# Cross-attention and a 64-expert FFN: order of the routing steps, buffer rings, and one TensorE wait

## The edit

The entries' places are computed one slot earlier, behind the scores and interleaved with the residual, after five steps alone; TensorE's order within a slot and ScalarE's publish move with them. The raw w1 ring has six buffers instead of three, the raw w2 ring five instead of two, the lists ten instead of eight, and the gathered rows four instead of three, the fourth in the memory of the blanks, which GpSimd clears behind its last entries. Lists are loaded with a partition's rows side by side. In the expert stretch the w2 casts and subtractions come last in a unit, and the second gate-up block waits for the first h of the unit before instead of all three.

```diff
-RAW1, LISTS, XGS = 3, 8, 3
+RAW1, RAW2, FRONT, LISTS, XGS = 6, 5, 5, 10, 4
-        raw2 = two("raw2_", [P, 2, D])
-        xg = [sb(f"xg{i}", [P, 3, D]) for i in range(XGS)]
+        xg = [sb(f"xg{i}", [P, 3, D]) for i in range(XGS - 1)]
+        xg.append(blank[:].rearrange("p n c -> p (n c)")[:, 0:3 * D].bitcast(F32).rearrange("p (t d) -> p t d", t=3))
+        raw1 += [sb(f"raw1_{i}", [P, DK * 2 * F]) for i in range(3, RAW1)]
+        raw2 += [sb(f"raw2_{i}", [P, 2, D]) for i in range(2, RAW2)]
...
-                rows = table[bass.ds(at, u.rows), :].rearrange("(t p) c -> p t c", p=u.m)
+                rows = table[bass.ds(at, u.rows), :].rearrange("(p t) c -> p t c", p=u.m)
...
             load_w1(Unit(0))
             load_w1(Unit(1))
             load_w2(Unit(0))
-            load_w1(Unit(2))
-            load_w2(Unit(1))
+            for n in range(2, FRONT):
+                load_w1(Unit(n))
+                load_w2(Unit(n - 1))
             for i in range(4):
                 sp.wait_ge(tabled[i], B // 4 * ENTERS * 16)
-            for n in range(4):
+            for n in range(5):
                 load_list(Unit(n))
+            for n in range(FRONT, RAW1):
+                load_w1(Unit(n))
+            for n in range(FRONT - 1, RAW2):
+                load_w2(Unit(n))
             for r in range(STATIC):
-                if r + 4 == STATIC:
+                if r + RAW1 == STATIC:
                     sp.wait_ge(c_plan, PLAN)
-                early_stage(load_list, r + 4)
+                early_stage(load_list, r + 5)
                 if r > 0:
-                    early_stage(load_w1, r + 2)
-                early_stage(load_w2, r + 1) if r > 0 else None
+                    early_stage(load_w1, r + RAW1 - 1)
+                    early_stage(load_w2, r + RAW2 - 1)
...
# GpSimd, behind the entries
-            pool.wait_ge(const_pool, CONSTS)
-            gather(Unit(0))
-            gather(Unit(1))
+            nc.gpsimd.memset(xg[XGS - 1], 0.0).then_inc(const_pool, 1)
+            pool.wait_ge(const_pool, CONSTS + 1)
+            for n in range(XGS - 1):
+                gather(Unit(n))
             for r in range(STATIC + 2):
-                early_stage(gather, r + 2)
+                early_stage(gather, r + XGS - 1)
                 stage(scatter, r - 2)
...
# VectorE, attention
             def slot(s):
                 Chain.start_again(dve)
-                if s.n == TOTALS_AT + 1:
-                    dve.wait_ge(plan_ps, 1)
-                    turns(place_entries(s - 4), replaceable(), ranks(), remap())
-                else:
-                    going = [scales(s)]
-                    batches(s, (4, lambda b: going.append(place_entries(b))), (3, lambda b: going.append(top(b))),
-                            (-2, lambda b: going.append(norm(b))))
-                    turns(*going)
+                going = [scales(s)]
+                batches(s, (3, lambda b: going.append(top(b))), (-2, lambda b: going.append(norm(b))))
+                turns(*going)
+                taking_turns(s, (4, count_tokens))
                 taking_turns(s, (0, score))
                 if s.n == 0:
                     constants()
-                taking_turns(s, (1, resid))
-                taking_turns(s, (4, count_tokens))
+                if s.n == TOTALS_AT:
+                    dve.wait_ge(plan_ps, 1)
+                    turns(place_entries(s - 3), replaceable(), ranks(), remap())
+                else:
+                    going = []
+                    batches(s, (3, lambda b: going.append(place_entries(b))))
+                    for chain in going:
+                        for _ in range(AHEAD):   # AHEAD = 5
+                            next(chain)
+                    batches(s, (1, lambda b: going.append(resid(b))))
+                    turns(*going)
...
# VectorE, experts (ScalarE's w2_high moves in the same way, behind h_high)
-                stage(w2_low, r)
                 stage(h_rest, r)
                 stage(h_low, r)
+                stage(w2_low, r)
...
# ScalarE, attention
-                batches(s, (2, norm_x1), (3, exps), (-1, norm_x), (2, copy_xn2T), (0, exp_scores), (-1, copy_xnT), (4, publish))
+                batches(s, (2, norm_x1), (3, exps), (-1, norm_x), (2, copy_xn2T), (4, publish), (0, exp_scores), (-1, copy_xnT))
...
# TensorE
-                batches(s, (1, turn_probs), (0, scores), (1, readout), (2, turn_xn2), (-1, turn_xn), (2, logits), (3, places))
+                batches(s, (1, turn_probs), (0, scores), (3, places))
                 if s.n == TOTALS_AT:
                     totals()
-                batches(s, (4, spread))
+                batches(s, (2, turn_xn2), (4, spread), (1, readout), (2, logits), (-1, turn_xn))
...
                 if m == 0:
                     wait(pe, silu_s, u.n * 2)
+                elif m == 1:
+                    wait(pe, h_s, u.n * 3 - 2)
                 else:
                     wait(pe, h_s, u.n * 3)
```

More of the change, by code:

```diff
@@ L220, in program @@
         prow = sb("prow", [1, 2 * E + 2 * MAX_OVER + 1], I32)
-        raw1 = [sb(f"raw1_{i}", [P, DK * 2 * F]) for i in range(RAW1)]
+        raw1 = [sb(f"raw1_{i}", [P, DK * 2 * F]) for i in range(3)]
         raw2 = two("raw2_", [P, 2, D])
@@ L288, in program @@
         plan_ps = sem("plan_ps"); c_plan = sem("c_plan")
-        w1_in = [sem(f"w1_in{i}") for i in range(RAW1)]; w2_in = sem2("w2_in")
+        w1_in = [sem(f"w1_in{i}") for i in range(RAW1)]; w2_in = sems("w2_in", RAW2)
         list_in = [sem(f"list_in{i}") for i in range(LISTS)]
@@ L487, in load_w2 @@
             def load_w2(u):
-                split_wait(sp, w2l_s, u.units_freed(2))
+                split_wait(sp, w2l_s, u.units_freed(RAW2))
                 e = weights_of(u)
-                sp.dma_start(raw2[u.on(2)][:, 0, :], w2a[bass.ds(e, 1)].rearrange("a p f -> (a p) f")).then_inc(w2_in[u.on(2)], 16)
-                sp.dma_start(raw2[u.on(2)][0:FR, 1, :], w2b[bass.ds(e, 1)].rearrange("a p f -> (a p) f")).then_inc(w2_in[u.on(2)], 16)
+                sp.dma_start(raw2[u.on(RAW2)][:, 0, :], w2a[bass.ds(e, 1)].rearrange("a p f -> (a p) f")).then_inc(w2_in[u.on(RAW2)], 16)
+                sp.dma_start(raw2[u.on(RAW2)][0:FR, 1, :], w2b[bass.ds(e, 1)].rearrange("a p f -> (a p) f")).then_inc(w2_in[u.on(RAW2)], 16)
             load_w1(Unit(0))
@@ L521, in _ @@
             split_wait(sp, w1_in[LAST.on(RAW1)], (overs + LAST.turn(RAW1) + 1) * 16 * W1_PARTS)
-            split_wait(sp, w2_in[LAST.on(2)], (overs + LAST.turn(2) + 1) * 32)
+            split_wait(sp, w2_in[LAST.on(RAW2)], (overs + LAST.turn(RAW2) + 1) * 32)
             split_wait(sp, gathered[LAST.on(XGS)][0], (overs + LAST.turn_of_tile(XGS, 0) + 1) * 16)
@@ L579, in _ @@
             nc.gpsimd.memset(of_expert[:], 0.0).then_inc(const_pool, 1)
-            for i in range(XGS):
+            for i in range(XGS - 1):
                 nc.gpsimd.memset(xg[i][:], 0.0).then_inc(const_pool, 1)
@@ L915, in w2_low @@
                 b = u.on(2)
-                v.tensor_tensor(w2l[b][:], raw2[b][:, 0, :], w2h[b][:, 0, :].bitcast(F32), ALU.subtract)
-                v.tensor_tensor(w2h[b][FR:P, 1, :], raw2[b][0:FR, 1, :], w2h[b][0:FR, 1, :].bitcast(F32),
+                v.tensor_tensor(w2l[b][:], raw2[u.on(RAW2)][:, 0, :], w2h[b][:, 0, :].bitcast(F32), ALU.subtract)
+                v.tensor_tensor(w2h[b][FR:P, 1, :], raw2[u.on(RAW2)][0:FR, 1, :], w2h[b][0:FR, 1, :].bitcast(F32),
                                 ALU.subtract).then_inc(w2l_s, 1)
@@ L926, in _ @@
                 early_stage(x_low, r + 1, (2,))
-                stage(w2_low, r)
                 stage(h_rest, r)
                 stage(h_low, r)
+                stage(w2_low, r)
             def late(u):
                 h_gate(u)
-                w2_low(u)
                 h_rest(u)
                 h_low(u)
+                w2_low(u)
             def next_over(u):
@@ L1054, in w2_high @@
             def w2_high(u):
-                act.wait_ge(w2_in[u.on(2)], (u.turn(2) + 1) * 32)
+                act.wait_ge(w2_in[u.on(RAW2)], (u.turn(RAW2) + 1) * 32)
                 wait(act, y_ps, u.tiles_freed(2))
                 b = u.on(2)
-                a.copy(w2h[b][:, 0, :], raw2[b][:, 0, :])
-                a.copy(w2h[b][0:FR, 1, :], raw2[b][0:FR, 1, :]).then_inc(w2h_s, 1)
+                a.copy(w2h[b][:, 0, :], raw2[u.on(RAW2)][:, 0, :])
+                a.copy(w2h[b][0:FR, 1, :], raw2[u.on(RAW2)][0:FR, 1, :]).then_inc(w2h_s, 1)
             w1_high(Unit(0))
@@ L1067, in _ @@
                 early_stage(x_high, r + 1, (2,))
-                stage(w2_high, r)
                 stage(silu_rest, r)
                 stage(h_high, r)
+                stage(w2_high, r)
                 stage(y_out, r - 1)
@@ L1075, in late @@
                 silu_gate(u)
-                w2_high(u)
                 silu_rest(u)
                 h_high(u)
+                w2_high(u)
                 y_out(u)
@@ L1262 @@
 DVE_CONSTS = 13 + len(CAP_STEPS)
```

(3 more changed lines are left out.)

## What the kernel has to compute

```python
x = x + xattn(layernorm(x), ctx, mask)        # x [16,112,512], ctx [16,375,512]
# the FFN, on h = layernorm(x) as 1792 tokens of 512
probs = softmax(h @ gate_weight.T)            # 64 experts
top_val, top_idx = top_k(probs, 8); top_val /= clip(top_val.sum(-1), 1e-12)
# experts that are only in someone's last four choices and are similar (>= 0.5)
# to one of someone's first four are mapped to it
rerouted = mapping[top_idx]; rerouted[:, :4] = top_idx[:, :4]
gate, up = split(ragged_dot(h[tok], gate_up_proj[e].T), 2)   # F = 192
y = ragged_dot(silu(gate) * up, down_proj[e].T)
x = x + zeros.at[tok].add(y * w)
```

## Baseline

| | before |
|---|---|
| median of 3 runs | 803.65 us (803.39 to 803.84) |
| profiled execution, own time | 804.16 us |
| span of the profiled execution | 802.4 us |
| PE / DVE / ACT / POOL busy | 672.9 / 542.2 / 450.2 / 515.1 us |
| mean granted TensorE clock | 0.939 |
| DMA moved | 189.93 MB, mean 237 GB/s |

### Its profile

The page is one execution under the profiler, slowest core; times in us unless marked ns, Lnnn a source line. Parts: engine busy times, 40 slices in busy tenths (PEclk is TensorE's granted clock), DMA queues, the critical chain, the costliest instruction groups (busy, mean ns, idle before and its releaser), DMA issues. The chain is left out here.

```text
span 802.4 us, 15215 instructions
## 1 busy us (share of the span) xinstructions
PE 672.9 (84%) x4278; PEld 557.7 (69%) x4278; DVE 542.2 (68%) x1213; ACT 450.2 (56%) x891; POOL 515.1 (64%) x461
## 2 busy tenths in 40 slices
PE   4999999630699999999998998989899998999740
PEld 2555665420589999888988888878787887878630
DVE  5599998761376666776677777776767767677611
ACT  3445544310366666667766766757666675757520
POOL 6047777776738877887766666676657666666431
PEclk9999999755699999999999999999999999999965
DMA  8999998414659999999999999999999999999476
GB/s 306 356 331 321 339 345 292 139 45 127 184 157 222 243 248 228 246 238 258 237 278 258 270 243 248 249 240 260 234 248 237 245 242 247 233 232 255 104 126 159
DMA packets 107557, 189.93 MB, mean 237 GB/s; under 512 B 33521, under 2 KB 35441, under 8 KB 106065
## 3 DMA queue, kind: packets, MB, share of 16 engines
q1 hardware_dynamic: 74274, 125.61, 50.5%
q0 software_dynamic: 33200, 63.35, 37.7%
HBM read 143.40 MB, written 56.24 MB: 249 GB/s over the span
## 5 line engine op out<-in xcount | busy, mean ns | idle before, releaser
L1223 PE MATMUL bank<-xh,w1h 128*128 128x256 f32 (+7 forms) x768 | 228.7, 298 | 22.6 <-DVE h L887 22.4
L1225 PE MATMUL bank<-xh,w1l 128*128 128x256 f32 (+7 forms) x768 | 219.8, 286 | 0.0
L1224 PE MATMUL bank<-xl,w1h 128*128 128x256 f32 (+7 forms) x768 | 219.7, 286 | 0.0
L608 POOL DMA_INDIRECT xg<-normed_tokens,list x145 | 159.2, 1098 | 62.6 <-issue 55.8
L1223 PEld LDWEIGHTS bank<-xh,w1h 128*128 128x128 f32 x768 | 146.9, 191 | 28.5 <-issue 28.2
L617 POOL DMA_INDIRECT out_rows<-ys,list x73 | 116.7, 1599 | 72.9 <-ACT ys L1040 60.4
L903 DVE TENSOR_TENSOR xl<-bank,xh 128x448 fp32r<-128x448 f32 (+3 forms) x145 | 84.3, 616 | 116.5 <-ACT xh L1047 115.5
L592 POOL DMA_INDIRECT list_table<-token,slot x112 | 111.5, 996 | 69.1 <-ACT token L1001 35.2
L617 POOL DMA_INDIRECT second_sum<-ys,list x70 | 111.2, 1589 | 64.5 <-ACT ys L1040 43.5
L1224 PEld LDWEIGHTS bank<-xl,w1h 128*128 128x128 f32 x768 | 147.2, 192 | 0.1
L1225 PEld LDWEIGHTS bank<-xh,w1l 128*128 128x128 f32 x768 | 146.8, 191 | 0.0
(11 more groups left out here) (204 smaller groups left out, 1082.1 us busy)
## 6 DMA issues: line engine op xcount, KB each, us to landing
raw<-in_w SPq DMA_DIRECT2D x195, 256.0 KB
raw<-in_w2a SPq DMA_DIRECT2D x65, 256.0 KB, 4.9
ctxT_s<-in_ctxT SPq DMA_DIRECT2D x16, 768.0 KB, 6.4
ctx_s<-in_ctx SPq DMA_DIRECT2D x16, 768.0 KB, 8.1
raw<-in_w2b SPq DMA_DIRECT2D x65, 128.0 KB, 5.8
list_table<-blank SPq DMA_DIRECT2D x30, 256.0 KB, 6.9
x_in<-in_x SPq DMA_DIRECT2D x16, 224.0 KB, 3.9
out_rows<-x SPq DMA_DIRECT2D x16, 224.0 KB, 8.2
```

The lines of the kernel that those rows point to most:

```text
L608: pool.indirect_dma_start(xg[u.on(XGS)][0:u.m, t, :], None, normed, bass.IndirectOffsetOnAxis(ap=lists[u.on(LISTS)][0:u.m, t, 0:1], axis=0 ...
L1223: pe.matmul(bank[m][:, 0:W], wh, mh, start=(c == 0), stop=False)
L1224: pe.matmul(bank[m][:, 0:W], wh, ml, start=False, stop=False)
L1225: mm = pe.matmul(bank[m][:, 0:W], wl, mh, start=False, stop=(c == DK - 1))
```

## A guess before measuring

The prediction took GpSimd's chain of 112 entry scatters to bound the attention stretch and TensorE the expert stretch; 803.6 - 5 - 12 = 787 us, 8 times in 10 between 773 and 799.

## Measured

The edit cost 0.58% of the run time.

The changed kernel took 809.41 us (median of 10 runs, 807.57 to 812.89) against 805.03 us for the kernel before on the same chip (10 runs, 803.39 to 806.12): a ratio of 1.0058, 95% interval 1.0042 to 1.0074. It is slower by 0.6%, where 787 us was forecast. The profiled execution took 808.71 us, with a span of 806.9 us and a mean granted clock of 0.938.

A forecast was written before the change was run, and what follows sets the result against it.

The forecast's parts named there:

- the 5 us booked as a gain ahead of the experts: Attention stretch: spreading batch 0's slots in the first half of slot 4 takes 5 us off the entry chain's start and end.
- The expert stretch would gain 12 us: Expert stretch: 12 us of 31 us of waits go, as part comes back as other waits.
- a finer wait: Second gate-up block: with w2 moved last, it removes nearly all of TensorE's 22.4 us wait for the previous unit's h.
- The fourth gather buffer: Expert stretch: it takes part of TensorE's 8.6 us of waits for gathers.
- the way to slower: Attention slots: VectorE's residual waits behind five more steps; 1.5 us more per slot over 16 slots gives about 812 us; slower 0.08.
- the wider rings: Raw weight buffers: they give nothing by themselves, as the trace shows no wait for raw weights in steady state.

## Afterwards

### Why the prediction was wrong

The forecast was 787 us, faster by 2%; 809.4 us was measured against 805.0 us before, slower by 0.6%. The main cause: the change gave 12.2 us in the two-tile expert units, and lost 8.8 us in the three-tile units and 6.9 us ahead of the experts. The gain and the loss in the units come from one edit, the w2 work at the end of each unit; with that edit alone the kernel before went to 800.99 us (ratio 0.9941), and with the edit taken out of the three-tile units alone the changed kernel went to 800.69 us. The 6.9 us come from longer slots in the attention stretch and from weight loads queued ahead of the expert lists. So the two steps that failed are the 5 us booked as a gain ahead of the experts, and the three-tile units, for which nothing was booked.

**The expert stretch would gain 12 us.** In the two-tile units it did, 12.2 us, but not for the reason given; that the number agrees is luck. The forecast held that TensorE is the limit, that its largest wait is of the second gate-up block for the previous unit's h, and that a finer wait removes it. With the finer wait alone the units of 256 rows stayed at 8.49 us and the kernel at 805.19 us (ratio 0.9996). The fourth gather buffer, from which it hoped for part of 8.6 us of waits, gave nothing either: with three buffers and the w2 work last, the two-tile units took 359.0 us, against 359.1 in the changed kernel, though TensorE waited 20.4 us for gathered rows. What failed is reading a stall as a cause. A unit of two tiles is bound by a closed loop of ScalarE and VectorE, on which TensorE doesn't lie. The kernel before, ScalarE and VectorE through one unit of 256 rows, from one cast of h's high part, hh, to the next (ys are the weighted output rows, xh, w1h and w2h the high parts that ScalarE casts, xl, w1l and w2l the low parts that VectorE subtracts; timeline: start, us, engine):

```profile
499.91 0.62 ACT L1030 CAST hh<-h 128x512 fp32r<-128x512 f32 x1 [2.81 <-DVE h L887]
...
500.43 1.26 ACT L1040 ACTIVATE ys<-bank,list 128x512 f32<-128x512 f32 x2
...
501.59 1.07 ACT L1047 CAST xh<-bank 128x512 fp32r<-128x512 f32 x2
...
502.52 1.50 ACT L1052 CAST w1h<-raw 128x1536 fp32r<-128x1536 f32 x1
...
504.06 1.76 DVE L909 TENSOR_TENSOR w1l<-raw,w1h 128x1536 fp32r<-128x1536 f32 x1 [0.50 <-ACT w1h L1052]
...
506.07 0.69 DVE L916 TENSOR_TENSOR w2l<-raw,w2h 128x512 fp32r<-128x512 f32 x1
...
506.77 0.69 DVE L917 TENSOR_TENSOR w2h<-raw,w2h 64x512 fp32r<-64x512 f32 x1
...
507.48 0.42 DVE L886 TENSOR_TENSOR h<-sg,bank 64x256 f32<-64x256 f32 x1
...
508.39 0.62 ACT L1030 CAST hh<-h 128x512 fp32r<-128x512 f32 x1 [2.80 <-DVE h L887]
```

Each line starts within 0.15 us of the end of the line that it needs (the first h, at 505.74 us, lies between w1l and w2l), and the loop takes 508.39 - 499.91 = 8.48 us, the unit's time. ScalarE waits 2.8 us for h while it stands in line with ys, xh and w1h behind that wait; VectorE has the two w2 subtractions, 1.41 us, ahead of h. In the changed kernel the subtractions have left the loop and the w2 casts have come into it, between hh and ys:

```profile
518.96 0.62 ACT L1044 CAST hh<-h 128x512 fp32r<-128x512 f32 x1 [2.52 <-DVE h L901]
519.48 0.61 ACT L1072 CAST w2h<-raw 128x512 fp32r<-128x512 f32 x1
...
520.00 0.61 ACT L1073 CAST w2h<-raw 64x512 fp32r<-64x512 f32 x1
520.52 1.25 ACT L1054 ACTIVATE ys<-bank,list 128x512 f32<-128x512 f32 x2
...
522.62 1.50 ACT L1066 CAST w1h<-raw 128x1536 fp32r<-128x1536 f32 x1
...
524.15 1.76 DVE L923 TENSOR_TENSOR w1l<-raw,w1h 128x1536 fp32r<-128x1536 f32 x1 [0.51 <-ACT w1h L1066]
...
526.27 0.42 DVE L900 TENSOR_TENSOR h<-sg,bank 64x256 f32<-64x256 f32 x1
...
527.18 0.62 ACT L1044 CAST hh<-h 128x512 fp32r<-128x512 f32 x1 [2.53 <-DVE h L901]
```

Out go 1.41 us, in come 1.04, and the loop takes 8.22 us: 0.26 less, where the two figures give 0.37; from the first h to the next line VectorE now takes 0.45 us instead of 0.33. Over 45 units of 7.7 to 8.2 us that is the 12.2 us. The Trainium skill, page "PSUM — Partial Sum Buffer", section "Engine vs sequencer instructions", states that the queues of ScalarE and VectorE are strict FIFO; by that rule a wait for h holds up all casts behind it, and this trace agrees: ScalarE stood 2.80 us ahead of hh, and ys, xh and w1h came only behind it. The forecast also put ScalarE, VectorE and GpSimd at some 6.5 us of an 8.5 us unit; the busy shares at 400 to 600 us give 5.7, 6.2 and 5.6. Busy time does not show such a loop, as each engine waits for the other in it.

**Nothing was booked for the three-tile units.** The forecast read that TensorE has no idle time there and concluded that the edit can only remove waits. But an order can also add them. In the three-tile units TensorE transposes the third tile of the next unit between two gate-up blocks, into the bank of the first tile, and so waits for that tile's xl. The w2 casts, now ahead of ys and xh on ScalarE, delay it by 1.05 us. In the kernel before, the transposes (L1205) of a 336-row unit began 0.59 us behind the end of that xl (L903); in the changed kernel it is 0.15 us, so the slack was about 0.44 us. The kernel before (both tiles' xl are in one line, the first ends half-way):

```profile
296.46 1.16 DVE L903 TENSOR_TENSOR xl<-bank,xh 128x448 fp32r<-128x448 f32 x2 [1.32 <-ACT xh L1047]
297.67 0.55 PE L1205 MATMUL bank<-ident,xg 112*128 112x112 f32 x4
```

Each unit of 336 rows went from 10.17 to 10.69 us. The units of 288 rows had no such slack in the kernel before (0.15 us) and lost 0.3 us each; what offsets the rest of the 1.05 us there was not worked out. The changed kernel, a unit of 336 rows:

```profile
305.07 0.75 ACT L1044 CAST hh<-h 128x672 fp32r<-128x672 f32 x1 [1.11 <-DVE h L901]
305.73 0.62 ACT L1072 CAST w2h<-raw 128x512 fp32r<-128x512 f32 x1
...
306.25 0.62 ACT L1073 CAST w2h<-raw 64x512 fp32r<-64x512 f32 x1
306.78 1.83 ACT L1054 ACTIVATE ys<-bank,list 112x512 f32<-112x512 f32 x3
...
308.50 0.94 ACT L1061 CAST xh<-bank 128x448 fp32r<-128x448 f32 x2
309.12 1.16 DVE L917 TENSOR_TENSOR xl<-bank,xh 128x448 fp32r<-128x448 f32 x2 [0.82 <-ACT xh L1061]
...
309.89 0.57 PE L1219 MATMUL bank<-ident,xg 112*128 112x112 f32 x4 [0.31 <-DVE xl L917]
...
314.26 0.44 ACT L1038 ACTIVATE sg<-bank 64x336 f32<-64x336 f32 x1 [2.68 <-PE bank L1241]
...
315.82 0.75 ACT L1044 CAST hh<-h 128x672 fp32r<-128x672 f32 x1 [1.11 <-DVE h L901]
```

Here the loop does go through TensorE: transpose, two gate-up blocks, silu, h and hh again, 10.75 us later. With the w2 work put back in these units alone, they took 167.9 us in place of 176.4. In the second unit the same order doubled TensorE's wait for xl, from 1.4 to 2.8 us.

**Attention and routing would end 5 us earlier.** The step that failed is that the end of the entries follows their start and the lists follow the end. The entries did start 4.2 us earlier. But in the kernel before a slot took 8.73 us and GpSimd's seven entries 9.1 us on average (144.4 us for 111 entries, 1.30 us each), so the margin on which that step rested was 0.4 us a slot. The new order made most slots 9.11 us and some up to 9.9, and the one that holds the last batch's residual 12.1 us in place of 7.5 (from the first step of ScalarE in it to the first in the next). GpSimd waited 6.8 us for later batches, 3.5 of them behind that one slot, and the entries ended 1.4 us later. The forecast had named longer slots as the way to slower, with 1.5 us each, where most grew by 0.4. The plan of the experts came 8 us later (its first row at 183.7 us instead of 175.8). And the wider rings, said to give nothing by themselves, cost here: the sync queue issues weights from the plan on and the lists behind them. With five units in front it went from 185.03 to 203.73 us without a break of more than 1.0 us. The changed kernel, the sync queue:

```profile
185.03 3.59 SPq L487 DMA_DIRECT2D raw<-in_w  x6
...
195.11 1.38 SPq L487 DMA_DIRECT2D raw<-in_w  x3
...
199.44 1.57 SPq L487 DMA_DIRECT2D raw<-in_w  x3
201.77 0.34 SPq L493 DMA_DIRECT2D raw<-in_w2a  x1
...
203.73 4.77 SPq L480 DMA_DIRECT2D list<-list_table  x5
206.68 1.07 POOL L616 DMA_INDIRECT xg<-normed_tokens,list  x1 [8.55 <-DMA list<-list_table]
```

GpSimd had issued its last entry at 195.8 us and stood 8.55 us waiting for a list. With three units in front, the first list went out at 197.8 us and the kernel took 805.09 us, some 4.5 us less. With the slots alone put back in the old order the first gate-up came 3.9 us earlier, and the kernel took 807.75 us. That these two costs overlap was seen in the trace, not tested in a kernel with both undone. What within the slot makes it longer was read only: VectorE's places wait for the spread of the batch before, 16.2 us in 14 waits against 8.1 in 11, and TensorE does that spread behind its own waits for the top-8. In the slot of 12.1 us VectorE waited 2.2 us for the spread and 1.9 us for the readout, which TensorE now does late in a slot; its six matmuls took 5.31 us at a granted clock of 0.50 (154 to 160 us), where they took 2.81 us in the slots before. In the kernel with three units in front the clock was 0.51 at 155 to 158 us only, and the slot took 10.5 us. The new list layout was in no run by itself.

### What to carry to other kernels

A stall on the busiest engine says where the loop shows, not what drives it: follow one unit through all engines, from an instruction to the same one a unit later, and price a move by what it takes out of that closed loop and what it puts in. Do this once for each size of unit, as the loops differ; an order that gains 0.27 us in one can lose 0.5 us in another, and it costs nothing to choose by size. Loads that are issued early for later use stand in front of whatever the same queue has to issue next: count the queue's own issue time against the moment when that is due.

### What the runs showed of the hardware

- Removing one semaphore wait from TensorE took away 22.4 us of stall on h, and others grew in its place (on gathered rows from 8.6 to 22.3 us, on w1l to 5.9 us); the time changed by nothing that could be measured (ratio 0.9996).
- The sync queue's issue of one unit's weights, three DMAs of 256 KB, one of 256 and one of 128 KB, took about 4.1 us of its own time, the register loads between them among it (191.20 to 195.11 and 195.11 to 199.44 us, from one unit's start to the next). The Trainium skill, page "Perfetto Trace Analysis", section "What 'DMA-bound' means", names the issuing sequencer as a limit of a DMA-bound kernel, apart from the DMA engines that move the data. This trace agrees as far as it goes: the first list was issued 0.9 us behind the last weight load, and the kernel with two units fewer in front issued it 5.9 us earlier; but the DMA engines were busy too, with a share of 0.88 at 185 to 204 us.
- GpSimd's clearing of the fourth gather buffer, 128x1536 values, took 1.40 us, and lay within its wait for the first list.
- TensorE's granted clock came back to 2.4 GHz with the first experts and fell to 1.2 GHz again in the second unit in three of the four kernels that have the w2 work last in the three-tile units: 0.50 at 232 to 237 us with the slots put back, 0.52 at 230 to 233 us with three units in front, 0.50 at 226 to 229 us with that edit alone. In all four TensorE waited 2.8 us for xl there, and the clock fell in this wait or right behind it; in the changed kernel it stayed at 2.4 GHz. The second unit took 15.1, 13.9 and 13.7 us with the fall and 12.3 without. In the four kernels with the w2 work early in these units the wait was 1.4 us, the clock did not fall, and the unit took 10.9 to 11.1 us. What decides whether it falls is open.
